# Query softmax by tanh, running sums inverted alone, scalar floors, a chunked last tile and new instruction orders

## The diff under test

The softmax over two codes becomes 1 plus tanh of plus or minus half the difference. The tanh is in ScalarE's list beside Silu, and its results go to SBUF. The keys' running sum is inverted by itself, with its 1e-9 as the bias of the Ln; the intermediate values are in SBUF where they were in PSUM, and the constant factor moves to the eviction of the transposed outputs. The floors of the block maxima are a maximum with a scalar, where they were a maximum over a pair whose second half held the floor. One tile of the last batch row, tile 0, is dequantised, transposed, evicted and multiplied in three chunks of 128 columns (before, tile 3 of the last row was dequantised on VectorE in one piece). Products that nobody reads are 14, 3, 2 and 2, where they were 18, 3, 2, 2, 3, 3, 3 and 3. All five instruction lists are in new orders.

```diff
 def w_floor(n):
-    return nc.vector.tensor_reduce(w_max[:, w_blocks(n)], w_abs[:, w_blocks(n), :], AX.X, ALU.max)
+    return nc.vector.tensor_scalar(w_max[:, w_blocks(n)], w_abs[:, w_blocks(n)], GRID_MAX * MIN_SCALE, None, op0=ALU.max)
 def x_floor(b):
-    return nc.vector.tensor_reduce(x_max[:, b % 2, :], x_abs[:, :, :], AX.X, ALU.max)
+    return nc.vector.tensor_scalar(x_max[:, b % 2, :], x_abs[:, :], GRID_MAX * MIN_SCALE, None, op0=ALU.max)
-def q_relu(b, k):
-    nc.scalar.activation(q_rel[:, b % 2, :, 0:QC], qkv_in(k)[:, :, 0:QC], ACT.Relu)
-    return nc.scalar.activation(q_rel[:, b % 2, :, QC:HC], qkv_in(k)[:, :, 0:QC], ACT.Relu, scale=-1.0)
+def q_tanh(b, k):
+    nc.scalar.activation(q_t[:, b % 2, :, 0:QC], qkv_in(k)[:, :, 0:QC], ACT.Tanh, scale=-0.5)
+    return nc.scalar.activation(q_t[:, b % 2, :, QC:HC], qkv_in(k)[:, :, 0:QC], ACT.Tanh, scale=0.5)
-def q_exp(b, k):
-    return nc.scalar.activation(ps[:, k, EQ:SQ].rearrange("p (j c) -> p j c", j=TILES), q_rel[:, b % 2, :, :], ACT.Exp, scale=-1.0)
-def q_sum(k):
-    return nc.vector.tensor_reduce(q_sums(k), ps[:, k, EQ:SQ].rearrange("p (j c h) -> p j h c", j=TILES, c=CODE), AX.X, ALU.add)
-def denominators(b, k):
-    for c in range(CODE):
-        last = nc.vector.scalar_tensor_tensor(out=den[...], in0=kv[:, b % 2, :, KV + c * HEADS:KV + (c + 1) * HEADS], scalar=DEN_EPS, in1=q_sums(k),
-                                              op0=ALU.add, op1=ALU.mult)
-    return last
-def den_log(b), den_guess(b, k), den_product(b, k), den_reciprocal(b, k), q_scaled(b, k)
...
+def sum_log(b):
+    return nc.scalar.activation(den_ln[:, b % 2, :, :], k_sums(b), ACT.Ln, bias=tiny[:, 0:1])
+def sum_guess(b):
+    return nc.scalar.activation(den_g[:, b % 2, :, :], den_ln[:, b % 2, :, :], ACT.Exp, scale=-1.0)
+def sum_ratio(b):
+    return nc.vector.scalar_tensor_tensor(out=den_p[:, :, :], in0=k_sums(b), scalar=DEN_EPS, in1=den_g[:, b % 2, :, :], op0=ALU.add, op1=ALU.mult)
+def sum_inverse(b):
+    return nc.vector.scalar_tensor_tensor(out=den_r[:, :, :], in0=den_p[:, :, :], scalar=2.0, in1=den_g[:, b % 2, :, :], op0=ALU.subtract, op1=ALU.mult)
+def q_scaled(b):
+    return nc.vector.scalar_tensor_tensor(out=q_n[:, b % 2, :, :], in0=q_t[:, b % 2, :, :], scalar=1.0, in1=den_r[:, :, :], op0=ALU.add, op1=ALU.mult)
-def h_dequant_psum(b, t, n, k):
+def h_dequant_chunk(b, t, c, k):
+    ...
+    return nc.vector.tensor_tensor(blocks(hq[:, b % 2, t, chunk(c)], width), blocks(ps[:, k, chunk(c)], width), spread(h_max[...], width), ALU.mult)
+def hq_transpose_chunk(b, t, c, k), hq_evict_chunk(b, t, c, k), down_chunk(b, t, c, k, first)
 # GpSimd's list, its end
-o_products(7), h_dequant(7, 0, 1), h_dequant(7, 2, 1), h_dequant(7, 1, 1)
+h_dequant(7, 3, 1), h_dequant(7, 2, 1), o_products(7), h_dequant(7, 1, 1)
 # TensorE's list, its end
-hq_transpose(7, 2, 3), down(7, 0, 2), hq_transpose(7, 1, 7), o_projection_tile(7, 2, 6), down(7, 2, 6), down(7, 1, 1)
+o_transpose(7, 2), down(7, 2, 1), hq_transpose(7, 1, 4), o_projection_tile(7, 0..3), down(7, 1, 2)
```

More of the change, by code:

```diff
@@ new lines, in _ @@
+            act.wait_ge(wT_done, 1)
+            w_evict(0, 1).then_inc(wev_done, 1)
+            k_exp(1, 2).then_inc(kexp_done, 1)
+            nc.scalar.preload_act_table_set(SILU_SET)
+            act.wait_ge(gate_done, 1)
+            silu(0, 2, 0).then_inc(silu_done, 1)
+            act.wait_ge(xqT_done, 2)
+            xq_evict(1, 1).then_inc(xqev_done, 1)
+            q_tanh(1, 2).then_inc(qtanh_done, 1)
+            act.wait_ge(gate_done, 2)
+            silu(0, 1, 6).then_inc(silu_done, 1)
@@ L1036, in _ @@
-            den_guess(1, 2).then_inc(denguess_done, 1)
+            act.wait_ge(hrec_done, 3)
+            h_rscale(0, 1, 1).then_inc(hr_done, 1)
+            x_normalised_act(5).then_inc(xn_done, 1)
+            h_rscale(0, 3, 1).then_inc(hr_done, 1)
+            act.wait_ge(h_done, 6)
+            act.wait_ge(yh_done, 2)
+            h_square(0, 1, 1, 1).then_inc(sqh_done, 1)
+            sum_log(1).then_inc(denlog_done, 1)
+            act.wait_ge(xnT_done, 5)
+            x_evict(4, 0).then_inc(xnt_done, 1)
@@ new lines, in _ @@
+            nc.scalar.preload_act_table_set(LOG_SET)
+            act.wait_ge(ocodes_done, 2)
+            k_exp(3, 6).then_inc(kexp_done, 1)
+            act.wait_ge(h_done, 10)
+            h_square(0, 0, 1, 1).then_inc(sqh_done, 1)
+            act.wait_ge(h_done, 11)
+            h_square(0, 2, 1, 2).then_inc(sqh_done, 1)
+            act.wait_ge(oT_done, 2)
+            o_evict(1, 4).then_inc(ot_done, 1)
+            h_rscale(1, 2, 2).then_inc(hr_done, 1)
+            act.wait_ge(ot_done, 2)
@@ new lines, in _ @@
+            h_square(1, 0, 2, 4).then_inc(sqh_done, 1)
+            act.wait_ge(gate_done, 16)
+            silu(4, 3, 0).then_inc(silu_done, 1)
+            act.wait_ge(gate_done, 19)
+            silu(3, 0, 2).then_inc(silu_done, 1)
+            silu(4, 2, 6).then_inc(silu_done, 1)
+            act.wait_ge(hqT_done, 2)
+            hq_evict(0, 2, 7).then_inc(hqev_done, 1)
+            act.wait_ge(gate_done, 20)
+            silu(4, 0, 0).then_inc(silu_done, 1)
+            act.wait_ge(hqT_done, 3)
@@ new lines, in _ @@
+            hq_evict(0, 3, 2).then_inc(hqev_done, 1)
+            silu(4, 1, 1).then_inc(silu_done, 1)
+            act.wait_ge(qh_done, 5)
+            h_square(1, 2, 2, 4).then_inc(sqh_done, 1)
+            x_rscale(5).then_inc(xr_done, 1)
+            act.wait_ge(xnT_done, 6)
+            x_evict(5, 0).then_inc(xnt_done, 1)
+            x_normalised_act(6).then_inc(xn_done, 1)
+            act.wait_ge(hrec_done, 8)
+            h_rscale(2, 2, 2).then_inc(hr_done, 1)
+            act.wait_ge(oT_done, 3)
@@ new lines, in _ @@
+            o_evict(2, 0).then_inc(ot_done, 1)
+            act.wait_ge(hqT_done, 4)
+            hq_evict(0, 0, 7).then_inc(hqev_done, 1)
+            act.wait_ge(yx_done, 6)
+            act.wait_ge(ot_done, 3)
+            x_square(5, 0).then_inc(sqx_done, 1)
+            act.wait_ge(hqT_done, 5)
+            hq_evict(1, 0, 6).then_inc(hqev_done, 1)
+            h_rscale(2, 0, 2).then_inc(hr_done, 1)
+            act.wait_ge(hqT_done, 6)
+            hq_evict(1, 1, 5).then_inc(hqev_done, 1)
@@ new lines, in _ @@
+            act.wait_ge(yh_done, 9)
+            act.wait_ge(xnt_done, 7)
+            act.wait_ge(h_done, 20)
+            h_square(3, 0, 2, 5).then_inc(sqh_done, 1)
+            hq_evict(2, 3, 7).then_inc(hqev_done, 1)
+            act.wait_ge(hqT_done, 11)
+            hq_evict(2, 1, 0).then_inc(hqev_done, 1)
+            act.wait_ge(xqT_done, 6)
+            xq_evict(5, 3).then_inc(xqev_done, 1)
+            act.wait_ge(xnT_done, 8)
+            x_evict(7, 7).then_inc(xnt_done, 1)
+            act.wait_ge(kmax_done, 6)
@@ L1216, in _ @@
[L1216 to L1217 removed]
+            act.wait_ge(hqT_done, 13)
+            hq_evict(3, 1, 7).then_inc(hqev_done, 1)
+            act.wait_ge(hqT_done, 14)
+            hq_evict(3, 2, 5).then_inc(hqev_done, 1)
+            silu(6, 3, 2).then_inc(silu_done, 1)
+            act.wait_ge(hqev_done, 14)
+            act.wait_ge(yh_done, 12)
+            h_square(4, 0, 2, 5).then_inc(sqh_done, 1)
+            act.wait_ge(gate_done, 27)
@@ new lines, in _ @@
+            h_rscale(6, 0, 2).then_inc(hr_done, 1)
+            act.wait_ge(qkv_done, 7)
+            v_evict(6, 0).then_inc(vev_done, 1)
+            act.wait_ge(hqT_done, 19)
+            hq_evict(4, 3, 4).then_inc(hqev_done, 1)
+            hq_evict(4, 0, 2).then_inc(hqev_done, 1)
+            act.wait_ge(denlog_done, 5)
+            sum_guess(4).then_inc(denguess_done, 1)
+            act.wait_ge(hqT_done, 20)
+            hq_evict(5, 0, 2).then_inc(hqev_done, 1)
+            act.wait_ge(hqT_done, 21)
@@ L1253, in _ @@
+            hq_evict(4, 1, 3).then_inc(hqev_done, 1)
+            act.wait_ge(hrec_done, 16)
+            h_rscale(6, 2, 2).then_inc(hr_done, 1)
+            act.wait_ge(hqT_done, 22)
+            hq_evict(5, 2, 5).then_inc(hqev_done, 1)
+            act.wait_ge(h_done, 29)
+            act.wait_ge(hqev_done, 22)
+            h_square(6, 0, 2, 5).then_inc(sqh_done, 1)
+            act.wait_ge(kvtotal_done, 6)
+            sum_log(5).then_inc(denlog_done, 1)
             act.wait_ge(ocodes_done, 5)
@@ new lines, in _ @@
+            act.wait_ge(gate_done, 32)
+            silu(7, 1, 2).then_inc(silu_done, 1)
+            act.wait_ge(hrec_done, 17)
+            h_rscale(7, 2, 1).then_inc(hr_done, 1)
+            act.wait_ge(oT_done, 5)
+            o_evict(4, 7).then_inc(ot_done, 1)
+            silu(7, 0, 3).then_inc(silu_done, 1)
+            act.wait_ge(hqT_done, 25)
+            hq_evict(6, 1, 2).then_inc(hqev_done, 1)
+            act.wait_ge(qn_done, 6)
+            q_tanh(7, 5).then_inc(qtanh_done, 1)
+            hq_evict(6, 0, 1).then_inc(hqev_done, 1)
@@ new lines, in _ @@
+            sum_guess(6).then_inc(denguess_done, 1)
+            hq_evict(5, 1, 0).then_inc(hqev_done, 1)
```

(351 more changed lines are left out.)

1833 lines of the change are left out of this document (674 added, 1159 removed).

## The program it belongs to

```python
# x: (8, 512, 128), 16 heads of 8, codes of 2, feed-forward width 352
xn = layernorm(x)
q, k, v = split(xn @ w_qkv.T)                        # per head
q = softmax(einsum('bhtd,hcd->bhtc', q, code) * s, -1) * s     # over the 2 codes
k = einsum('bhtd,hcd->bhtc', k, code) * s
k_exp = exp(k - max(k, axis=time))
sums = cumsum(k_exp, time)
kv = cumsum(einsum('bhtc,bhtd->bhtcd', k_exp, v), time) / (sums[..., None] + 1e-09)
attn = merge(einsum('bhtc,bhtcd->bhtd', q, kv)) @ w_out.T
def fp4(a):                                          # blocks of 16 of the last axis
    scale = maximum(max(abs(block)) / 6, 1e-12)
    return round_to_grid(block / scale) * scale
h = silu(fp4(xn) @ fp4(w_gate).T) * (fp4(xn) @ fp4(w_up).T)
out = x + attn + fp4(h) @ fp4(w_down).T
```

## Baseline

| what | value |
|---|---|
| median of three runs | 131.05 us |
| the profiled execution's own time | 131.78 us |
| its span | 130.0 us, 2429 instructions |
| PE busy | 124.0 us (95%) |
| DVE busy | 119.7 us (92%) |
| POOL busy | 114.3 us (88%) |
| ACT busy | 103.9 us (80%) |
| PE clock granted | full in all slices |

### Its profile

How to read it: one execution, slowest core, us unless ns; L and a number is a source line. 1 busy time by engine, 2 the same in 40 slices (tenths; PEclk the granted TensorE clock), 3 DMA queues, 4 the chain that set the end, 5 groups by cost and what they waited for, 6 DMA issues and landing times.

```text
span 130.0 us, 2429 instructions
## 1 busy us (share of the span) xinstructions
PE 124.0 (95%) x815; PEld 104.5 (80%) x815; DVE 119.7 (92%) x283; ACT 103.9 (80%) x267; POOL 114.3 (88%) x123
## 2 busy tenths in 40 slices
PE   3998899999999999999999999999999999999992
PEld 3997877875768666699989868788898799999992
DVE  2798999999999899999999999999999999999921
ACT  0379999999999999899898999756984869748350
POOL 5467679689899999999999999999999999999740
PEclk9999999999999999999999999999999999999999
DMA  3896000000000000000020020002000200002042
GB/s 113 250 313 216 0 8 0 3 0 3 0 0 5 0 0 0 0 0 5 0 81 3 0 83 5 0 0 81 0 0 5 81 0 0 0 5 81 0 161 81
DMA packets 4363, 5.14 MB, mean 40 GB/s; under 512 B 576, under 2 KB 2432, under 8 KB 4352
## 3 DMA queue, kind: packets, MB, share of 16 engines
q1 hardware_dynamic: 3264, 4.44, 10.2%
q10 hardware_dynamic: 1088, 0.56, 1.4%
HBM read 2.90 MB, written 2.10 MB: 38 GB/s over the span
## 4 chain that ended last, share of the span: by engine, by line
PE 84%; ACT 12%; issue 1%; POOL 1%; DVE 0%; POOLq 0%
PE ps L587 17%; PE ps L511 14%; PE ps L514 14%; PE ps L569 8%; PE ps L633 6%; PE ps L577 5%; PE ps L378 5%; ACT xn L358 3%; PE ps L468 3%; PE ps L423 3%; PE ps L469 3%; PE ps L370 2%; PE ps L400 2%; PE ps L504 2%; ACT xn_t L374 1%; ACT L1002 1%
## 5 line engine op out<-in xcount | busy, mean ns | idle before, releaser
L587 PEld LDWEIGHTS ps<-wd_t,hq_t 128*128 128x128 f32 x192 | 23.6, 192 | 1.7 <-ACT hq_t L573 0.3
L587 PE MATMUL ps<-wd_t,hq_t 128*128 128x128 f32 x192 | 24.9, 275 | 0.0
L514 PE MATMUL ps<-wu_t,xq_t 128*128 128x352 f32 x64 | 24.0, 467 | 0.0
L511 PE MATMUL ps<-wg_t,xq_t 128*128 128x352 f32 x64 | 23.4, 468 | 0.3 <-ACT silu_sb L517 0.2
L532 POOL TENSOR_TENSOR yh<-h,h_r 128x704 f32<-128x704 f32 (+1 forms) x20 | 22.8, 1148 | 0.5 <-ACT h_r L529 0.3
L565 POOL TENSOR_TENSOR hq<-qh,h_max 128x704 f32<-128x704 bf16 (+1 forms) x19 | 22.1, 1166 | 0.7 <-DVE qh L548 0.7
L420 POOL TENSOR_TENSOR kv<-kv 128x288 f32<-128x288 f32 x24 | 19.2, 801 | 1.0 <-DVE kv L415 0.6
L573 ACT ACTIVATE hq_t<-ps 128x384 f32<-128x384 f32 x32 | 14.8, 490 | 5.1 <-PE ps L569 5.0
L520 DVE TENSOR_TENSOR h<-silu_sb,ps 128x352 f32<-128x352 f32 x32 | 15.8, 497 | 0.2 <-ACT silu_sb L517 0.2
L463 POOL TENSOR_TENSOR o_codes<-kv,q_n 128x1024 f32<-128x1024 f32 x8 | 15.8, 1975 | 0.0
L517 ACT ACTIVATE silu_sb<-ps 128x352 f32<-128x352 f32 x32 | 14.2, 462 | 1.6 <-PE ps L511 1.2
(11 more groups left out here) (123 smaller groups left out, 283.3 us busy)
## 6 DMA issues: line engine op xcount, KB each, us to landing
x_all<-x SPq DMA_DIRECT2D x8, 256.0 KB, 4.5
out<-x_all SPq DMA_DIRECT2D x7, 256.0 KB, 2.0
out<-x_all SPq DMA_DIRECT2D x4, 64.0 KB, 1.6
w_raw<-w_down ACTq DMA_DIRECT2D x1, 176.0 KB, 4.4
w_raw<-w_up ACTq DMA_DIRECT2D x1, 128.0 KB, 3.2
w_raw<-w_gate SPq DMA_DIRECT2D x1, 128.0 KB, 3.0
wqk_raw<-w_qkv ACTq DMA_DIRECT2D x1, 128.0 KB, 4.8
wqkv_t<-w_qkv ACTq DMA_DIRECT2D x1, 64.0 KB, 4.5
```

What stands on the lines that cost most here:

```text
L511: return nc.tensor.matmul(ps[:, k, 0:FF], xq_t[:, b % 2, t * P:(t + 1) * P], wg_t[:, :], start=True, stop=True)
L514: return nc.tensor.matmul(ps[:, k, 0:FF], xq_t[:, b % 2, t * P:(t + 1) * P], wu_t[:, :], start=True, stop=True)
L587: last = nc.tensor.matmul(ps[:, k, t * P:(t + 1) * P], hq_t[:, b % 2, t, c * P:(c + 1) * P], wd_t[:, c * P:(c + 1) * P], start=(first and ...
```

## Forecast, written ahead of the run

The prediction saw no single limit: VectorE and ScalarE full from 12 to 40 us, VectorE and GpSimd from 60 to 80 us, GpSimd alone limiting after the change from about 40 us. 131.05 - 2 - 0.5 = 128.5 us, between 126.0 and 131.4 us.

## Measured

The kernel now needs 2.8% more time.

The changed kernel takes 135.24 us (133.82 to 135.71) where the kernel before takes 131.3 us beside it: 1.028 times as long, with a 95% interval of 1.0235 to 1.0333. The prediction was 128.5 us, between 126.0 and 131.4 us. TensorE's clock was granted in full in both.

What follows compares the result with a forecast made beforehand.

Steps and rivals of the forecast that it cites:

- VectorE's 6 us: VectorE, per batch row: dropping the code sum and two denominator products (2.3 + 2.7 us), plus smaller savings, frees about 6 us.
- The floors: VectorE: shortening the eleven floors of the block maxima and removing two memsets saves an estimated 1 to 1.5 us.
- What can come back is GpSimd's early idle time: Before 40 us: GpSimd, with 4.3 us idle, starts about 2 us sooner and stays full.
- The end: Kernel's end: output products before the last dequantisation and projection beside the last eviction save about 0.5 us.
- The way to the other side: Late batch rows: GpSimd waits some 0.5 us each on ScalarE or VectorE, giving 132.5 us; slower by over 1% had 0.15.

## Review

### Why the prediction was wrong

**Main cause.** The change moved the intermediates of the reciprocal and of the queries' softmax from PSUM to SBUF, and with that three small VectorE operations per batch row got two tensors from SBUF. Such an operation waits until the GpSimd operation in flight is over, unless it gets in ahead of it. The 24 operations took 6.5 us of VectorE before and take 13.9 us now (means of 271, 270 and 272 ns became 766, 584 and 390 ns), on the engine that was all but full from 12 to 115 us (101.4 of 103 us). The profile books this wait inside the operation's busy time, so VectorE's busy share, which was taken ahead of the prediction as work, holds waiting now. Shown from both sides: with the reciprocal's first guess alone moved to SBUF in the kernel before, no order changed, it took 136.45 us where it takes 131.3; with the changed kernel's three operations reading one SBUF tensor each, it took 129.68 us where it takes 135.24. The Trainium skill has this in "SBUF — State Buffer", section "SBUF: two separate sides": VectorE and GpSimd share a port pair as an exclusive lock, which a VectorE operation with two SBUF inputs needs against a GpSimd operation that reads SBUF; the trace agrees, with ends 0.14 to 0.16 us behind GpSimd's.

**The step that failed** is the sum of VectorE's work: "VectorE's 6 us" of saving, made of groups that vanish, with the three operations that stay left at their old durations. The prediction listed what is removed and added, but did not ask where the operands of the remaining operations lie. In place of 6 us saved, VectorE was busy 4.1 us longer: the wait added 6.5 us, and the rest of the change took off 2.4 us.

**The 6 us were too large even without the wait**, since they add up the busy times of groups (5.0 us for the sum over codes and the two denominator products). Successive operations of VectorE overlap at their ends in the records: the groups of the kernel before add up to 137.9 us, on an engine that was busy 119.7 us. With the 24 operations of those groups taken out of the trace of before, VectorE's busy time falls by 2.6 us.

**The floors were mis-sized.** The scalar floors and two memsets fewer were to give another 1 to 1.5 us. The maximum with a scalar took 245 ns on average for the activations' eight floors where the reduction over pairs took 204, and 157 ns for the weights' three where it took 194, so the floors cost some 0.2 us more, about what the memsets saved.

**What can come back is GpSimd's early idle time: borne out in size, and given back later.** GpSimd, idle 4.3 us from 12 to 40 us, was to start about 2 us sooner. With the wait taken away, by letting the three operations read one SBUF tensor each, GpSimd's busy time up to 40 us was 32.5 us (7.24 + 6.16 + 19.13) where it was 30.7 us (6.98 + 6.20 + 17.51): 1.8 us. In the changed kernel it was 32.1 us (7.31 + 6.12 + 18.62), so 1.4 us were won; but from 40 to 115 us GpSimd was busy 71.1 of 75 us where it had been busy 74.4, and so lost 3.3 us, 4.1 us of its idle time in that kernel being waits for the queries that VectorE scaled. That the 1.8 us came so near the 2 us is in part luck: the 2 us were a third of 6 us, and VectorE was relieved of 2.4 us in all. What else brought GpSimd forward, the new orders for one, was not taken apart.

**The end: expected 0.5 us, found nothing.** The output products were put ahead of the last dequantisation to shorten the end. From the end of GpSimd's last operation to the end of the span it was 5.0 us before (124.99 to 130.0) and is 5.3 us now (128.10 to 133.4), and 5.3 us too with the wait taken away (122.65 to 127.9). TensorE still has the last of the output codes' transposes and a product to do when the last dequantisation ends, and starts that tile's transpose 0.8 us later; before it was 0.6 us.

**The way to the other side that the prediction named** was GpSimd waiting for VectorE or ScalarE once per late batch row, at 132.5 us. The symptom was there: GpSimd's output products waited for the scaled queries 4.1 us in 6 times, and the kernel before had no such wait. The reason given, the new order, was not it: with the three operations reading one tensor each, the same order left 0.2 us of it, and the kernel took 129.68 us.

**What was right, and what stays open.** Without the wait the change does save time: 1.6 us (129.68 us against 131.3), where 2.5 us were forecast. That is everything else in the change together, deletions, orders, chunks and 16 unread products fewer, in a kernel that leaves the arithmetic of the three operations out; no part of it was tried by itself, and neither was a kernel with the full arithmetic and no wait. That VectorE and GpSimd are the limits from 40 us on fits their busy times, but no run shows it: TensorE is booked as busy all the time from 40 to 115 us as well (75.0 of 75 us before), and 84% of the chain that ended last was TensorE's before, 86% with the wait taken away.

### What to carry to other kernels

Where GpSimd is busy all the time, look up where each operand of a VectorE operation lies before counting it: with one operand in PSUM an operation on 128 elements a partition took 270 ns, with two in SBUF up to 2.1 us. Moving an intermediate from PSUM to SBUF "to free PSUM" is a change of time even if no instruction is added. When a group's mean jumps at an equal shape, compare the ends of its single operations with the other engines' ends. And the busy times of groups are not to be added up for a saving: where operations overlap in the records, taking 5.0 us of groups away freed 2.6 us of the engine.

### What the runs showed of the hardware

- The wait can last over more than one operation. In the changed kernel the den_p (the inversion's first product) at 99.06 us was not let in between two GpSimd operations that ran back to back, and took 2.12 us. That was the exception: the den_p at 51.79 us, for one, ended 0.15 us behind the first of two such operations (51.40 to 52.18 us, the next from 52.14 us). Why the one was passed over is open.
- The wait can go the other way. In the kernel before with the reciprocal's first guess moved to SBUF, two VectorE operations whose records begin 0.10 and 0.14 us after GpSimd's took no longer than usual, and GpSimd's took 0.96 and 0.99 us, where the same operations take 0.78 and 0.79 us in the kernel before:

```profile
26.80 0.96 POOL L288 TENSOR_TENSOR w_dq<-w_q,w_max 128x352 f32<-128x352 bf16 x1
26.90 0.23 DVE L454 TENSOR_TENSOR den_p<-den_g,den 128x128 f32<-128x128 f32 x1
...
38.29 0.99 POOL L533 TENSOR_TENSOR yh<-h,h_r 128x352 f32<-128x352 f32 x1
38.43 0.22 DVE L457 SCALAR_TENSOR_TENSOR den_r<-den_p,den_g 128x128 f32<-128x128 f32 x1
```

- The scalar maximum, with one SBUF tensor in and an SBUF tensor out, shows something like it in three of its eight activations' floors. In the changed kernel they took 0.39, 0.26 and 0.47 us (at 12.48, 22.04 and 64.08 us), and each ended 0.04 us behind a GpSimd operation, the last at 64.55 us behind one that ended at 64.51; another, at 55.24 us with GpSimd idle, took 0.17 us. No run took these waits away by themselves.

```profile
55.24 0.17 DVE L461 TENSOR_SCALAR x_max<-x_abs 128x32 f32<-128x32 f32 x1
...
63.13 1.38 POOL L514 TENSOR_TENSOR yh<-h,h_r 128x704 f32<-128x704 f32 x1
...
64.08 0.47 DVE L461 TENSOR_SCALAR x_max<-x_abs 128x32 f32<-128x32 f32 x1
```
